# Cross-attention and squared-ReLU FFN on one core: the sixteen squares behind the up product moved from VectorE and POOL to ScalarE

## The diff under test

The same product is written with ScalarE's square function, and each `sq` item stands in ScalarE's list right behind its `aup`. The other lists lose their `sq` items and keep their order.

```diff
-        def square(eng, e):
+        def square(eng, e, on_act=False):
 
             g, v = int(e[0][2]), e[1]
             taken(eng, (f"up{g}", v))
...
-            h = whole[g % 2][:]
-            eng.tensor_tensor(inner[:, 2 * g:2 * g + 2, :], h, h, ALU.mult).then_inc(square_ready[g], 1)
+            h, to = whole[g % 2][:], inner[:, 2 * g:2 * g + 2, :]
+            ins = eng.activation(to, h, ACT.Square) if on_act else eng.tensor_tensor(to, h, h, ALU.mult)
+            ins.then_inc(square_ready[g], 1)
...
+                elif what in ("sq0", "sq1", "sq2", "sq3"):
+                    square(act, e, True)
                 elif what in ("aup0", "aup1", "aup2", "aup3"):
```

In the list of ScalarE:

```diff
-aMT.16 ex.14.3 sc.q.3.0.1 aup1.0 ex.14.2 aup0.0 ex.15.1 acT.3 aMT.17 ex.15.2 aE.1 ex.15.3 ex.15.0 ex.16.0 ex.16.1
+aMT.16 ex.14.3 sc.q.3.0.1 aup1.0 sq1.0 ex.14.2 aup0.0 sq0.0 ex.15.1 acT.3 aMT.17 ex.15.2 aE.1 ex.15.3 ex.15.0
...
-aup1.1 ex.28.1 ex.28.2 aup3.1 aup2.1 aMT.30 ex.28.3 aMT.31 ex.29.0 ex.29.2 ex.29.1 ax2.5 ex.31.3 ex.31.1 ex.31.2
+sq0.1 ex.27.2 ex.27.3 ex.27.0 ex.27.1 ex.28.0 aMT.29 aup1.1 sq1.1 ex.28.1 ex.28.2 aup3.1 sq3.1 aup2.1 sq2.1 aMT.30
...
-aup2.3 aup3.3 aE.6 aE.7
+aE.4 aup0.2 sq0.2 aup1.2 sq1.2 aup2.2 sq2.2 aup3.2 sq3.2 ax2.6 ax2.7 aup0.3 sq0.3 aup1.3 sq1.3 aE.5 aup2.3 sq2.3
+aup3.3 sq3.3 aE.6 aE.7
```

More of the change, by code:

```diff
@@ L36 @@
 rd.17.3 rd.17.2 rd.17.0 rd.17.1 do.2 rd.18.3 dE.1 rd.18.2 rd.18.0 rd.18.1 pT.13 pT.14 rd.19.2 rd.19.0 rd.19.3
-rd.19.1 rd.20.2 rd.20.3 pT.15 rd.20.1 dW.2 dK.k.3 rd.20.0 rd.21.2 sq0.0 bn2.2 rd.21.3 rd.21.0 lo.k.3 pT.16 rd.22.3
-sq2.0 pT.17 rd.22.2 rd.21.1 do.3 rd.22.1 rd.22.0 dy.0 rd.23.3 bn3.0 rd.23.2 pT.19 pT.18 rd.23.0 dW.3 rd.23.1 rd.24.0
-bn2.3 rd.24.2 rd.24.1 rd.24.3 pT.20 do.4 nm2.2 dy.1 rd.25.3 rd.25.2 rd.25.0 dW.4 rd.25.1 rd.26.2 bn2.4 pT.21 rd.26.3
+rd.19.1 rd.20.2 rd.20.3 pT.15 rd.20.1 dW.2 dK.k.3 rd.20.0 rd.21.2 bn2.2 rd.21.3 rd.21.0 lo.k.3 pT.16 rd.22.3 pT.17
+rd.22.2 rd.21.1 do.3 rd.22.1 rd.22.0 dy.0 rd.23.3 bn3.0 rd.23.2 pT.19 pT.18 rd.23.0 dW.3 rd.23.1 rd.24.0 bn2.3
+rd.24.2 rd.24.1 rd.24.3 pT.20 do.4 nm2.2 dy.1 rd.25.3 rd.25.2 rd.25.0 dW.4 rd.25.1 rd.26.2 bn2.4 pT.21 rd.26.3
 rd.26.0 rd.26.1 rd.27.3 dE.2 pT.22 rd.27.2 rd.27.0 yg.0 rd.27.1 dE.3 rd.28.3 rd.28.2 pT.23 pT.24 rd.28.0 rd.28.1
[L41 to L44, removed]
+rd.29.3 rd.29.2 rd.29.1 rd.29.0 pT.25 rd.30.0 rd.30.1 do.5 rd.30.3 rd.31.2 rd.30.2 rd.31.3 dW.5 bn2.5 fin.0 rd.31.0
+rd.31.1 bn3.1 pT.27 pT.26 do.6 dy.2 bn3.2 pT.31 yg.1 dW.6 fin.1 pT.30 pT.28 dy.3 dE.4 pT.29 do.7 bn2.6 yg.2 dW.7
+bn2.7 dE.5 bn3.3 nm2.7 fin.2 dy.4 bn3.4 yg.3 yg.4 dE.6 fin.3 fin.4 dy.5 bn3.5 yg.5 dE.7 dy.6 bn3.6 yg.6 fin.5 fin.6
+dy.7 bn3.7 yg.7 fin.7
 """
@@ L54 @@
 ex.12.1 ex.12.0 ex.12.2 aMT.14 ex.12.3 aV.2 ex.13.2 ax2.1 ex.13.3 ex.13.0 ex.14.1 hi.q.3.0 aMT.15 ex.13.1 ex.14.0
-aMT.16 ex.14.3 sc.q.3.0.1 aup1.0 ex.14.2 aup0.0 ex.15.1 acT.3 aMT.17 ex.15.2 aE.1 ex.15.3 ex.15.0 ex.16.0 ex.16.1
[L56 to L60, removed]
-aup1.1 ex.28.1 ex.28.2 aup3.1 aup2.1 aMT.30 ex.28.3 aMT.31 ex.29.0 ex.29.2 ex.29.1 ax2.5 ex.31.3 ex.31.1 ex.31.2
-ex.31.0 ex.29.3 ex.30.1 ex.30.3 ex.30.0 ex.30.2 aE.4 aup0.2 aup1.2 aup2.2 aup3.2 ax2.6 ax2.7 aup0.3 aup1.3 aE.5
-aup2.3 aup3.3 aE.6 aE.7
+aMT.16 ex.14.3 sc.q.3.0.1 aup1.0 sq1.0 ex.14.2 aup0.0 sq0.0 ex.15.1 acT.3 aMT.17 ex.15.2 aE.1 ex.15.3 ex.15.0
+ex.16.0 ex.16.1 ex.16.3 ex.17.0 ex.17.1 sc.q.3.0.5 aMT.18 ex.17.2 aV.3 lddown.1 ex.16.2 ex.17.3 aMT.19 ex.18.1
+hi.k.3 aup3.0 sq3.0 ex.18.0 aup2.0 sq2.0 aMT.20 ex.18.3 sc.q.3.0.2 sc.k.3.1 ex.19.1 ex.18.2 sc.k.3.4 sc.k.3.0
+ex.19.3 ex.19.2 ex.19.0 aMT.21 ex.20.1 ex.20.0 ex.20.3 ex.20.2 ex.21.3 aMT.22 ex.21.2 ex.21.1 aMT.23 ex.21.0 aMT.24
+ex.22.1 ex.22.2 ex.22.3 ax2.2 ex.22.0 ex.23.1 ex.23.0 ex.23.2 ex.23.3 ax2.3 aMT.25 ex.24.1 ex.24.0 aE.2 aMT.26
+ex.24.3 ex.24.2 ex.25.1 ax2.4 ex.25.0 aE.3 ex.25.3 ex.25.2 aMT.27 ex.26.1 ex.26.0 aMT.28 ex.26.3 ex.26.2 aup0.1
+sq0.1 ex.27.2 ex.27.3 ex.27.0 ex.27.1 ex.28.0 aMT.29 aup1.1 sq1.1 ex.28.1 ex.28.2 aup3.1 sq3.1 aup2.1 sq2.1 aMT.30
+ex.28.3 aMT.31 ex.29.0 ex.29.2 ex.29.1 ax2.5 ex.31.3 ex.31.1 ex.31.2 ex.31.0 ex.29.3 ex.30.1 ex.30.3 ex.30.0 ex.30.2
+aE.4 aup0.2 sq0.2 aup1.2 sq1.2 aup2.2 sq2.2 aup3.2 sq3.2 ax2.6 ax2.7 aup0.3 sq0.3 aup1.3 sq1.3 aE.5 aup2.3 sq2.3
+aup3.3 sq3.3 aE.6 aE.7
 """
@@ L68 @@
 lo.k.2 mh.8 mh.9 lo.q.2.0 rs2.0 mh.10 nm2.0 pad.q.3.0 mh.11 xb.1 mh.12 xb.2 mh.13 mh.14 rs2.1 mh.15 mh.16 x2b.0
-mh.17 lo.q.3.0 sq1.0 mh.18 mh.19 pad.k.3 mh.20 sq3.0 mh.21 rs2.2 mh.22 rs2.3 mh.23 mh.24 nm2.3 mh.25 rs2.4 rs3.0
-nm2.4 mh.26 mh.27 mh.28 mh.29 xb.3 sq0.1 mh.30 rs2.5 mh.31 rs3.1 x2b.1 nm2.5 sq3.1 x2b.4 rs2.6 x2b.3 nm2.6 x2b.2
-rs3.3 rs2.7 rs3.2 x2b.6 sq0.3 x2b.5 x2b.7 rs3.4 sq2.3 rs3.5 rs3.6 rs3.7
+mh.17 lo.q.3.0 mh.18 mh.19 pad.k.3 mh.20 mh.21 rs2.2 mh.22 rs2.3 mh.23 mh.24 nm2.3 mh.25 rs2.4 rs3.0 nm2.4 mh.26
+mh.27 mh.28 mh.29 xb.3 mh.30 rs2.5 mh.31 rs3.1 x2b.1 nm2.5 x2b.4 rs2.6 x2b.3 nm2.6 x2b.2 rs3.3 rs2.7 rs3.2 x2b.6
+x2b.5 x2b.7 rs3.4 rs3.5 rs3.6 rs3.7
 """
```

## What the kernel has to compute

```python
def _L0_ffn_ref(hidden_states, gate_w, up_w, down_w, expert_weight, ln_gamma, ln_beta):
    ...
    h = jnp.einsum('bsh,hi->bsi', residuals, up_w)          # 256 -> 1024
    h = jnp.square(jax.nn.relu(h))
    shared_out = jnp.einsum('bsi,ih->bsh', h, down_w)       # 1024 -> 256
    moe_out = _mock_fused_moe(hidden_states, selected_experts, routing_weights, expert_weight)
    y = shared_out + moe_out
    ...
x = x + _L0_xattn_ref(_layernorm(x, axis=-1), ctx_1024, fside_BxSx2_0, ...)
x = x + _L0_ffn_ref(_layernorm(x, axis=-1), ...)
```

## The kernel as it stood

| | |
|---|---|
| time, median of 3 (lowest to highest) | 197.28 us (196.78 to 197.56) |
| the profiled execution: its time, its span | 197.1 us, 195.3 us |
| busy: TensorE, VectorE, ScalarE, POOL | 184.3, 153.0, 107.9, 87.3 us |
| chain of waits, share of the span | TensorE 82%, DMA 6%, VectorE 6%, ScalarE 1% |
| busy from 80 to 90 us: TensorE, VectorE, ScalarE, POOL | 9.72, 8.67, 7.11, 3.56 us |
| granted TensorE clock, mean | 0.995 of full |

### Its profile

One profiled execution on the slowest core, in us unless ns is written; L12 is line 12 of the kernel. 1 busy time (PEld: TensorE's weight loads), 2 busy tenths in 40 slices (PEclk: granted clock), 3 DMA queues, 4 the chain that ended last, 5 costly groups with the idle time before them and its releaser, 6 DMA issues.

```text
span 195.3 us, 6203 instructions
## 1 busy us (share of the span) xinstructions
PE 184.3 (94%) x2455; PEld 154.4 (79%) x2455; DVE 153.0 (78%) x347; ACT 107.9 (55%) x228; POOL 87.3 (45%) x167
## 2 busy tenths in 40 slices
PE   6799999999989999999999999998999999999990
PEld 6798798877767778788788778877888888888870
DVE  2898989999999999697889889979780257732793
ACT  3384576758777688775835558776272703113300
POOL 5987699923185423510502236105273003844431
PEclk9999999999999999999999999999999999999997
DMA  5628453661136330131470000000000000000006
GB/s 156 222 63 228 117 168 84 165 164 31 60 83 194 87 86 7 32 112 30 125 204 5 5 3 3 8 3 4 2 5 5 3 0 0 3 0 0 0 2 215
DMA packets 14245, 13.11 MB, mean 67 GB/s; under 512 B 2344, under 2 KB 13448, under 8 KB 14216
## 3 DMA queue, kind: packets, MB, share of 16 engines
q1 hardware_dynamic: 9288, 9.03, 15.9%
q10 hardware_dynamic: 4928, 3.69, 7.0%
HBM read 5.13 MB, written 1.05 MB: 32 GB/s over the span
## 4 chain that ended last, share of the span: by engine, by line
PE 82%; DMA 6%; DVE 6%; issue 2%; ACT 1%; SPq 1%; POOLq 0%; ACTq 0%; POOL 0%; DVEq 0%
PE ps L868 27%; PE ps L1029 15%; PE ps L988 14%; PE ps L902 13%; PE ps L893 7%; PE ps L862 5%; DMA qstack<-mT 3%; PE ps L931 2%; DVE mneg L769 2%; DMA x_sb<-in_x 2%; DMA qstack<-rotated_q 1%; ACT probs L649 1%; SPq L369 1%; DVE stats L687 1%; DVE by_cos_k L753 0%
## 5 line engine op out<-in xcount | busy, mean ns | idle before, releaser
L769 DVE TENSOR_REDUCE mneg<-ps 128x2 f32<-128x512 f32 x128 | 80.8, 677 | 7.5 <-PE ps L893 6.8
L649 ACT ACTIVATE probs<-ps 128x512 f32<-128x512 f32 x128 | 69.9, 593 | 24.7 <-PE ps L902 24.4
L902 PEld LDWEIGHTS ps<-qstack,kstack 32*128 32x128 f32 x576 | 34.3, 185 | 12.1 <-issue 10.6
L902 PE MATMUL ps<-qstack,kstack 32*128 32x128 f32 x576 | 42.4, 283 | 0.7 <-DMA qstack<-mT 0.6
L893 PE MATMUL ps<-kstack,qstack 32*128 32x256 f32 x288 | 35.6, 345 | 0.2 <-DMA qstack<-rotated_q 0.2
L988 PE MATMUL ps<-probs,vaug 128*32 128x128 f32 x1024 | 32.7, 275 | 0.7 <-ACT probs L649 0.4
L868 PE MATMUL ps<-x2nT,up 128*128 128x256 f32 x128 | 29.8, 383 | 0.6 <-DVE mneg L769 0.5
L1029 PE MATMUL ps<-down,trig 128*128 128x256 f32 x128 | 29.7, 383 | 0.0
L988 PEld LDWEIGHTS ps<-probs,vaug 128*32 128x32 f32 x1024 | 26.5, 110 | 3.1 <-issue 0.7
L553 POOL TENSOR_SCALAR mnat<-mneg 128x8 fp32r<-128x8 f32 x28 | 5.6, 202 | 51.8 <-DVE mneg L769 51.5
L868 PEld LDWEIGHTS ps<-x2nT,up 128*128 128x128 f32 x128 | 23.8, 190 | 4.1 <-DVE mneg L769 0.9
(11 more groups left out here) (94 smaller groups left out, 242.2 us busy)
## 6 DMA issues: line engine op xcount, KB each, us to landing
kstack<-hi_k SPq DMA_DIRECT2D x9, 128.0 KB, 2.9
up<-in_L_ffn_up_w SPq DMA_DIRECT2D x2, 512.0 KB, 4.1
result<-x_sb SPq DMA_DIRECT2D x8, 128.0 KB, 1.9
kstack<-hi_k ACTq DMA_DIRECT2D x7, 128.0 KB, 2.9
qstack<-hi_q SPq DMA_DIRECT2D x7, 128.0 KB, 2.5
kstack<-lo_k SPq DMA_DIRECT2D x6, 128.0 KB, 2.5
down<-in_L_ffn_down_w SPq DMA_DIRECT2D x3, 256.0 KB, 3.0
qstack<-lo_q SPq DMA_DIRECT2D x5, 128.0 KB, 2.7
```

The costliest lines, as they stand in the source:

```text
L649: act.activation(probs[M % NPROBS][:, i, :, :, :], bg(("ST", M, i))[:].rearrange("p (s t n) -> p s t n", s=2, t=T), ACT.Exp, scale=SCALE). ...
L769: emptied(dve.tensor_reduce(mneg[M % NNEG][:, i, :], bg(("S", M, i))[:].rearrange("p (s k) -> p s k", s=2), AX.X, ALU.max, negate=True), ( ...
L902: return pe.matmul(bg(("ST", M, i))[:, at:at + P], keys[:, tile(k)], queries, start=(s == 0 and k == 0), stop=(s == 1 and k == 1))
```

## A guess before measuring

TensorE was taken to bound the kernel, hardly stopping after the first fifth of the span. 197.28 - 0.2 (gain) + 0.3 (attention phase) + 0.2 (last four groups) gave about 197.6 us, range 196.5 to 199.0.

## On the chip

The kernel needs nearly the same time, 0.46% more.

Measured: 198.0 us (median of 15 runs, 197.6 to 199.73) against 197.23 us for the kernel before beside it; ratio 1.0046, 95% interval 1.0026 to 1.0066. The change made the kernel slower by 0.46%, about 0.9 us by the ratio and 0.8 us between the two medians. The profiled execution took 197.6 us, with a span of 195.8 us.

The account below looks back on a forecast made before the run.

Parts of the forecast that it names:

- slower the second likeliest case: The case that the kernel gets slower by more than 0.5%: chance 0.28, against 0.55 for within 0.5% and 0.17 for faster.
- the gain: Dense attention phase: two VectorE squares gone ahead of TensorE's waits for the row maxima (1.7 us in all); 0.2 us allowed.
- the loss in the attention phase: Attention phase: each square on ScalarE delays the exps queued behind it by 0.6 us, and late exps hold banks; 0.3 us.
- The place that was named: Around 80 us: two squares come within 1.3 us, ScalarE has little idle time, and exps run up to 1.2 us late.
- The argument for a faster outcome: VectorE and POOL slow each other, so relieving both removes nearly all waits for the maxima: about 196.0 us; faster 0.17.
- The end, the last four groups of the up product: From 182.34 us: rectify, square, rectify, square on ScalarE end near 184.8 instead of 184.6, so 0.2 us more.
- no time goes to switching function tables: ScalarE: no table switching expected from the added squares, as the kernel already mixes rectifying, copy and exp; no time counted.

## Looking back

### Why the prediction was right, and which of its terms were not

The main cause of the measured outcome: the squares stand in ScalarE's in-order list ahead of work that frees TensorE's PSUM banks or feeds it (rectifying steps, exps, small copies out of PSUM). In three places, near 82, 97 and 143 us, TensorE halts for that, and loses 0.45, 0.32 and 0.84 us. With the six squares there moved behind that work, and all sixteen still on ScalarE, the kernel took 196.41 us instead of 198.0 (ratios to the kernel before 0.9968 and 1.0046), and the three stretches were as long as before the change. So place cost the time in the attention phase, not the work.

Point by point:

- The forecast was 197.6 us, 0.3 above the kernel before, with slower the second likeliest case; 198.0 lies inside the range of 196.5 to 199.0. The direction and the mechanism of the losses held; the gain had another source than the one named. Two sizes were too small, the loss in the attention phase by 1.3 us and the gain by 0.4, and they offset each other in part. So it is partly luck that the forecast came within half a microsecond of the time: it put the rise at 0.3 us, and 0.9 was measured by the ratio.
- The step that was mis-sized: delays to the exps behind the squares were put at 0.3 us, in one place (around 80 us). Delays to the work behind the squares measured 1.61 us in three places. The place that was named gave 0.45; the prediction went by where ScalarE has little idle time, and so it named no other. The largest, at 143 us, lies in a stretch where ScalarE was busy only 4.0 of 10 us before the change (140 to 150 us): an engine with much idle time still has moments at which the next engine waits for its next item.
- The prediction spoke of exps alone. At 97 us TensorE waited for an exp, at 82 us for an exp and then for the copy of the transposed context, and at 143 us, the largest loss, for a rectifying step and then for a copy of 0.25 us, the transposed maxima.
- The gain was put at 0.2 us, for squares taken off VectorE ahead of the waits for the maxima. It measured 0.62 us and came from a square taken off POOL: beside it a VectorE multiply took 1.09 us instead of 0.29, and the row maxima queued behind it, which TensorE waits for, came late. With that square alone moved to ScalarE the kernel before fell from 197.31 to 196.66 us (ratio 0.9958); with it alone put back on POOL the changed kernel rose to 198.73 (ratio 1.0074), with the wait of 0.55 us in its trace again. The squares taken off VectorE gave nothing that the traces show: the stretches without one of these events changed by 0.03 us at most. The argument for a faster outcome, that VectorE and POOL slow each other, was right in kind, but it held for one wait of 0.55 us out of 1.7; 1.1 us of waits for the maxima stayed.
- The end, the last four groups of the up product, was put at 0.2 us for the sequence rectify, square, rectify, square, and measured 0.14. The chain ran as foretold, 0.63 us a square, and TensorE's weight loads, which had paused 0.26 us, paused 0.41:

```profile
182.93 0.60 ACT L678 ACTIVATE whole<-ps 128x512 f32<-128x512 f32 x1 [1.83 <-PE ps L872]
183.56 0.63 ACT L399 ACTIVATE trig<-whole 128x512 f32<-128x512 f32 x1
184.10 0.58 ACT L678 ACTIVATE whole<-ps 128x512 f32<-128x512 f32 x1
184.71 0.63 ACT L399 ACTIVATE trig<-whole 128x512 f32<-128x512 f32 x1
...
185.46 5.05 PEld L1033 LDWEIGHTS ps<-down,trig 128*128 128x128 f32 x24 [0.41 <-issue]
```

- That no time goes to switching function tables held: the sixteen squares, between exps, take 0.630 to 0.634 us each.

The terms add up: 0.45 + 0.32 + 0.84 - 0.62 + 0.14 = 1.13 us by the traces, against 0.9 us (0.5 to 1.3 by the interval) by the times. No kernel undid the 0.14 at the end by itself; it is read from the traces alone, where that stretch takes 7.38 us in all four kernels with the last squares on ScalarE, and 7.24 and 7.23 in the two without. The exp that fed the attention product at 97 us was tested only together with the place at 82, not by itself.

### What to carry to other kernels

When work is moved to an engine that runs its items in order, look at what stands right behind each new place: an eviction that frees a bank for the bottleneck engine, or a small copy on its path, can make the moved item cost time there, however idle the engine is on average (here 0.32 to 0.84 us a place, for one or two squares of 0.63). Put work with slack behind the urgent items, as soon as the bottleneck is in a stretch that needs nothing from that engine. And read starts from item to item on the bottleneck in both traces; the table of waits alone showed less than half of the loss (0.66 of 1.61 us).

### What the runs showed of the hardware

A POOL multiply of two SBUF operands (128x512, 1.04 us) lengthened a VectorE multiply of two SBUF operands from 0.29 to 1.09 us in the two kernels traced with that square, and without it the multiply took 0.29 us. VectorE's row maxima, which read PSUM, took their usual time beside a POOL addition of 1.27 us (two in 1.29 us). The Trainium skill ("SBUF — State Buffer", Terms) says that VectorE and GpSimd arbitrate for one pair of SBUF ports, held exclusively for a whole instruction, and that ScalarE has its own. The trace agrees for the two-operand multiply (held 0.8 us) and for ScalarE's squares (0.630 to 0.634 us whatever ran beside them). The hold is not general in these runs: the maxima show that not every VectorE instruction is held, and two VectorE squares (0.65 and 0.68 us) kept their usual time beside POOL's normalising step, which reads one tensor and was running before and during them (1.40 and 2.19 us, against 1.24 where it is shortest). So a hold of VectorE is shown for POOL work on two tensors only.

A square of 128x512 in float32 cost 0.63 us on ScalarE, 0.65 to 0.69 us on VectorE where nothing held it, and 1.04 us on POOL. VectorE's mean of 0.84 us on the page before came from three that ran beside a multiply or an addition of two tensors on POOL (1.15, 1.22 and 1.27 us); the other seven took 0.65 to 0.69.
